# Expert softmaxes of all groups beside self-attention, a Gelu-only expert stage, and biases folded into the self-attention weights

**Profile.** One profiled execution on the slowest core, in us unless ns is written; L12 is line 12 of the kernel. 1 busy time (PEld: TensorE's weight loads), 2 busy tenths in 40 slices (PEclk: granted clock), 3 DMA queues, 4 the chain that ended last, 5 costly groups with the idle time before them and its releaser, 6 DMA issues. The chain is left out here.

```text
span 1001.1 us, 27644 instructions
## 1 busy us (share of the span) xinstructions
PE 876.3 (88%) x8072; PEld 576.6 (58%) x8074; DVE 706.9 (71%) x1999; ACT 721.3 (72%) x2021; POOL 367.0 (37%) x756
## 2 busy tenths in 40 slices
PE   6999999998688857899999999999999999793443
PEld 4777777776577732344444444777777777451121
DVE  3787787887688835655555543778777877687886
ACT  4888888887355514888998896888888888433555
POOL 3454464454677531001101002446545544431110
PEclk9999999999999967999999999999999999755555
DMA  6111111110000000000000000111111110000000
GB/s 211 39 37 31 42 31 37 37 37 28 1 1 0 1 1 1 1 2 1 1 2 1 1 2 11 36 39 31 37 37 37 37 31 23 2 0 1 1 21 21
DMA packets 23523, 22.71 MB, mean 23 GB/s; under 512 B 2224, under 2 KB 22960, under 8 KB 23344
## 3 DMA queue, kind: packets, MB, share of 16 engines
q1 hardware_dynamic: 23472, 22.06, 7.3%
HBM read 21.00 MB, written 1.05 MB: 22 GB/s over the span
## 5 line engine op out<-in xcount | busy, mean ns | idle before, releaser
L447 ACT ACTIVATE probs<-scores_ps,neg_max 128x257 f32<-128x257 f32 x512 | 236.0, 474 | 27.8 <-DVE neg_max L526 27.5
L526 DVE TENSOR_REDUCE neg_max<-scores_ps 128x1 f32<-128x257 f32 x512 | 184.1, 417 | 43.2 <-PE scores_ps L287 43.2
L295 PE MATMUL bank<-cols_first,probs 128*128 128x128 f32 x1024 | 147.4, 276 | 1.3 <-DVE x_all L560 1.3
L224 POOL TENSOR_SCALAR veps<-mv 128x1 f32<-128x1 f32 x96 | 21.3, 222 | 317.4 <-DVE mv L218 317.2
L1222 ACT ACTIVATE probs<-scores_ps 128x512 f32<-128x512 f32 x205 | 111.4, 616 | 22.8 <-PE scores_ps L1115 18.3
L295 PEld LDWEIGHTS bank<-cols_first,probs 128*128 128x128 f32 x1024 | 115.5, 141 | 19.4 <-issue 16.3
L287 PE MATMUL scores_ps<-kT,q_bd 32*128 32x257 f32 x1024 | 110.7, 429 | 2.0 <-ACT probs L447 0.2
L447 ACT ACTIVATION_READ_ACCUMULATOR probs<-scores_ps,neg_max 128x1 f32 x512 | 104.2, 204 | 0.0
L669 POOL TENSOR_TENSOR oH<-oT 128x256 f32<-128x256 f32 x32 | 23.3, 727 | 191.1 <-DVE oT L553 191.1
L545 DVE COPY v_key<-bank 128x256 f32<-128x256 f32 x128 | 54.3, 424 | 46.9 <-PE bank L274 29.5
L1115 PE MATMUL scores_ps<-xw,disp 32*128 32x512 f32 x410 | 85.2, 655 | 0.0
(11 more groups left out here) (209 smaller groups left out, 1973.0 us busy)
## 6 DMA issues: line engine op xcount, KB each, us to landing
ctxT<-in_ctx_main SPq DMA_DIRECT2D x128, 128.0 KB, 2.0
cols_last<-in_cols_last SPq DMA_DIRECT2D x1, 1057.5 KB, 10.0
x_all<-in_x SPq DMA_DIRECT2D x1, 960.0 KB, 7.2
cols_moe<-in_cols_moe SPq DMA_DIRECT2D x1, 769.0 KB, 7.7
cols_self<-in_cols_self SPq DMA_DIRECT2D x1, 646.0 KB, 8.2
out_x<-x_all SPq DMA_DIRECT2D x1, 512.0 KB, 3.0
out_x<-x_all SPq DMA_DIRECT2D x1, 384.0 KB, 2.6
cols_first<-in_cols_first SPq DMA_DIRECT2D x1, 371.5 KB, 2.9
```

The source lines that it names most:

```text
L295: mm = pe.transpose(PTB[k][:, (c % 2 * KB + kb) * P:(c % 2 * KB + kb + 1) * P], probs[:, b, c, kb * P:(kb + 1) * P], ident[:])
L447: nc.scalar.activation(probs[:, b, c, :], bank[c][:, 0:KM + 1], ACT.Exp, bias=neg_max[:, b, c:c + 1], scale=1.0, accum_out=row_sum[:, b, c ...
L526: dve.tensor_reduce(neg_max[:, b, c:c + 1], bank[c][:, 0:KM + 1], AX.X, ALU.max, negate=True).then_inc(s["mx_sb"], 1)
```

**Starting point.**

| | before |
|---|---|
| time, median of 3 runs | 1002.18 us (1000.67 to 1007.3) |
| the profiled execution's own time | 1002.88 us |
| its span in the trace | 1001.1 us |
| TensorE matmul busy | 876.3 us (88%) |
| VectorE busy | 706.9 us (71%) |
| ScalarE busy | 721.3 us (72%) |
| GpSimd busy | 367.0 us (37%) |

**Reference program.**

```python
# self-attention of layer 0, on layernorm(x)
qkv = x @ Wqkv + bqkv
q = q * cos + rotate_half(q) * sin
k = k * cos + rotate_half(k) * sin
probs = softmax(einsum('bhtd,bhsd->bhts', q, k) / sqrt(D), axis=-1)
x = x + einsum('bhts,bhsd->bhtd', probs, v) @ Wout + bout      # heads joined

# soft mixture of experts of layer 0, on layernorm(x)
xn = rms_norm(x, gamma_x)
se = rms_norm(slot_embeds, gamma_slot)
logits = einsum('bsd,etd->bset', xn, se)
dispatch = softmax(logits, axis=1)                 # over the 32 tokens of a batch
slots = einsum('bsd,bset->betd', xn, dispatch)
h = gelu(slots @ w1, approximate=False)            # 512 hidden features
combine = softmax(logits.reshape(b, s, e * t), axis=-1)   # over the 512 slots
x = x + einsum('bnd,bsn->bsd', h @ w2, combine)
```

**Patch.** The part of the expert stage that ends in the two softmaxes (tokens, logits, `combT`, `disp`) goes into self-attention's turns, one to four groups behind it, with the results of all 16 groups kept in SBUF. The logits with slots in rows are computed by matmul instead of by transposing; tokens are normalised by one step from their mean and variance, whose power runs on GpSimd. The dispatch probabilities are normalised on GpSimd, and the copies of the two transposed tables move from VectorE to ScalarE. The expert stage keeps x w1, the hidden products, Gelu, combination and w2, with a ring of six banks. The self-attention biases are folded into the projection weights: the transposed normalised tokens get 1 added, and each weight gets (bias - column sum) / 128, made at the end of the first cross-attention; rotary is then one instruction of 512 columns, and ScalarE reads the values straight from PSUM. The core of the diff:

```diff
-    rows = [[("x0_bo", D)], [("s_bv", D), ("s_bo", D)], [("x1_bo", D)]]
+    rows = [[("x0_bo", D)], [("s_ball", 5 * D), ("s_bo", D)], [("x1_bo", D)]]
...
-        xrT = sb("xrT", [P, 2, P])
...
-        disp = sb("disp", [P, 2, SLOTS])
...
+        xrT = sb("xrT", [P, G, P])
+        c_nmax, c_sum, c_rec = sb("c_nmax", [P, 1]), sb("c_sum", [P, G]), sb("c_rec_sb", [P, G])
+        combT = sb("combT", [P, G, SLOTS])
+        disp = sb("disp", [P, G, SLOTS])
...
+            def logits(g):
+                if isinstance(g, int) and g == 0:
+                    pe.wait_ge(s["seT_sb"], 1)
+                pe.wait_ge(s["m_xrT"], g + 1)
+                at_least(pe, "m_cT", g)
+                pe.matmul(LB[:, :], of_group(xrT, g), seT[:], start=True, stop=True).then_inc(s["m_lg_mm"], 1)
...
+            def logits_T(g):
+                if isinstance(g, int) and g == 0:
+                    pe.wait_ge(s["f_wmean"], 2)
+                pe.wait_ge(s["m_xrT"], g + 1)
+                at_least(pe, "m_dT", g - 1)
+                at_least(pe, "m_dsub", g)
+                for k in range(NK):
+                    mm = pe.matmul(DB[:, k * P:(k + 1) * P], seT[:, k * P:(k + 1) * P], of_group(xrT, g), start=True, stop=True)
+                mm.then_inc(s["m_lgT_mm"], 1)
...
+            def turn_comb(g):
+                pe.wait_ge(s["m_c"], g + 1)
+                for k in range(NK):
+                    mm = pe.transpose(LB[:, k * P:(k + 1) * P], comb[:, k * P:(k + 1) * P], ident[:])
+                mm.then_inc(s["m_cT_mm"], 1)
+            def turn_disp(g):
+                pe.wait_ge(s["m_d"], g + 1)
+                up_to(pe, "m_dsub", G, g + 2)
+                at_least(pe, "m_dT", g)
+                for k in range(NK):
+                    mm = pe.transpose(DB[:, k * P:(k + 1) * P], d_p[:, k * BG:(k + 1) * BG].rearrange("p b q -> p (b q)"), ident[:])
...
+            def body(g, par, near):
+                if near(1, 1):
+                    project(g + 1)
+                if near(-1):
+                    project_out(g - 1)
+                if near(-3):
+                    turn_comb(g - 3)
+                if near(-4):
+                    turn_disp(g - 4)
+                if near(-2):
+                    logits(g - 2)
+                if near(-2):
+                    logits_T(g - 2)
+                if near(1, 1):
+                    project_v(g + 1)
+                if near(0):
+                    turn_probs(g)
+                if near(-1):
+                    turn_tokens(g - 1)
+                if near(1):
+                    scores(g + 1)
+                if near(2, 2):
+                    turn_x(g + 2)
+                if near(0):
+                    values(g, par)
...
+                nc.scalar.activation(xnT[:], XB[:, 0:P], ACT.Copy, bias=1.0, scale=1.0).then_inc(s["ln_xnT"], 1)
...
+            def body(g, par, near):
+                if near(1, 2):
+                    norm_T(g + 1)
+                if near(-3):
+                    comb_exp(g - 3)
+                if near(-1):
+                    values_copy(g - 1)
+                if near(0):
+                    exps(g)
+                if near(-3):
+                    disp_exp(g - 3)
+                if near(-3):
+                    comb_copy(g - 3)
+                if near(-4):
+                    disp_copy(g - 4)
+                if near(0, 1):
+                    value_blocks(g, par)
+                if near(0):
+                    probs_copy(g)
+                if near(-1):
+                    tokens_copy(g - 1)
...
+        def self_rotary(dve, g):
+            dve.wait_ge(s["s_qk_mm"], g + 1)
+            dve.wait_ge(s["s_qk"], g)
+            dve.tensor_tensor(qk_rot[:].rearrange("p i q -> p (i q)"), QKB[:, :], rotary, ALU.mult).then_inc(s["s_kr"], 1)
...
+        def bias_sums(pe, part):
+            if part == 0:
+                pe.wait_ge(s["f_wab"], 1)
+                pe.wait_ge(s["kT_sb"], BG * G)
+                pe.wait_ge(s["v_sb"], BG * G)
+                pe.matmul(KVB[:, 0:4 * D], ones[:], w_all[:, 0:4 * D], start=True, stop=True).then_inc(s["w_sum"], 1)
+            else:
+                pe.wait_ge(s["w_dif"], 1)
+                pe.matmul(KVB[:, 0:D], ones[:], w_all[:, 4 * D:5 * D], start=True, stop=True).then_inc(s["w_sum"], 1)
+        def bias_rows(dve, part):
+            cols = slice(0, 4 * D) if part == 0 else slice(4 * D, 5 * D)
+            dve.wait_ge(s["w_sum"], part + 1)
+            dve.tensor_tensor(r_s["ball"][:, cols], r_s["ball"][:, cols], KVB[:, 0:cols.stop - cols.start], ALU.subtract).then_inc(s["w_dif"], 1)
+            if part:
+                dve.wait_ge(s["w_dif"], 2)
+                dve.scalar_tensor_tensor(out=w_all, in0=r_s["ball"], scalar=1.0 / D, in1=w_all, op0=ALU.mult, op1=ALU.add).then_inc(s["w_self"], 1)
...
+            def body(g, par, near):
+                if near(-1):
+                    differences(g - 1)
+                if near(-4):
+                    disp_differences(g - 4)
+                if near(0, 1):
+                    self_rotary(dve, g)
+                if near(-1):
+                    sums(g - 1)
+                if near(-2):
+                    update(g - 2)
+                if near(1, 2):
+                    ln_apply(dve, 1, g + 1)
+                if near(-2):
+                    token_stats(g - 2)
+                if near(-1):
+                    reciprocals(g - 1)
+                if near(-1):
+                    normalise(g - 1)
+                if near(-4):
+                    disp_sum(g - 4)
+                if near(-2):
+                    tokens(g - 2)
+                if near(-4):
+                    disp_rec(g - 4)
+                if near(2, 2):
+                    ln_stats(dve, 1, g + 2)
+                if near(-3):
+                    comb_max(g - 3)
+                if near(-3):
+                    disp_max(g - 3)
+                if near(0):
+                    maxes(g)
...
+            def disp_out(g):
+                pool.wait_ge(s["m_drec"], g + 1)
+                at_least(pool, "m_dT_mm", g)
+                pool.tensor_tensor(d_p, d_e, d_rec[:].unsqueeze(2).broadcast_to([P, NK * BG, S]), ALU.mult).then_inc(s["m_d"], 1)
...
+            def body(g, par, near):
+                if near(-2):
+                    token_scale(g - 2)
+                if near(0, 1):
+                    key_blocks(pool, g)
+                if near(2, 2):
+                    ln_pow(pool, 1, g + 2)
+                if near(-4):
+                    disp_out(g - 4)
+                if near(-1):
+                    add_bias(pool, 1, g - 1, r_s["bo"])
+                if near(1, 1):
+                    self_rotate(pool, g + 1)
+                if near(1, 1):
+                    query_blocks(pool, g + 1)
...
-        RING = bank[0:4] + [bank[6]]
...
+        RING = bank[0:4] + [bank[6], KVB]
...
-        def moe_act(act, turn=None):
...
-                if near(1):
-                    comb_exp(g + 1)
-                if near(2):
-                    norm_T(g + 2)
-                if near(1):
-                    disp_exp(g + 1)
-                if near(0):
-                    gelu(g, 0)
-                if near(2):
-                    logits_copy(g + 2)
-                if near(0):
-                    gelu(g, 1)
-                if g == G - 1:
-                    xattn_act(act, 1, "x")
-                if near(0):
-                    gelu(g, 2)
-                if g == G - 1:
-                    xattn_act(act, 1, "q")
-                if near(0):
-                    gelu(g, 3)
+                for k in range(NK):
+                    if near(0):
+                        gelu(g, k)
...
```

More of the change, by code:

```diff
@@ L88, in perceiver @@
         w_s = {n: part[f"s_{n}"] for n in ("wq", "wqr", "wk", "wkr", "wv", "wo")}
-        b_s = {n: part[f"s_{n}"] for n in ("bq", "bqr", "bk", "bkr")}
-        r_s = {n: part[f"s_{n}"] for n in ("bv", "bo")}
+        w_all = packs["cols_self"][:, 0:5 * D]
+        rotary = packs["cols_self"][:, 6 * D:10 * D]
+        r_s = {n: part[f"s_{n}"] for n in ("ball", "bo")}
         gam_x, gam_s = part["gam_x"], part["gam_s"]
@@ L376, in body @@
                     q_proj(g + 1)
+                elif l == 0 and cur:
+                    bias_sums(pe, 0)
                 if cur:
@@ L389, in body @@
                     kv(g + 1, 1)
+                elif l == 0 and cur:
+                    bias_sums(pe, 1)
                 if cur:
@@ new lines, in turn_disp @@
+            def turn_disp(g):
[4 more added lines that the diff above has]
+                    mm = pe.transpose(DB[:, k * P:(k + 1) * P], d_p[:, k * BG:(k + 1) * BG].rearrange("p b q -> p (b q)"), ident[:])
+                mm.then_inc(s["m_dT_mm"], 1)
+            if turn == -2:
+                pe.wait_ge(s["w_rest"], 16 * NW_REST)
+                turn_x(0)
+                return
@@ L831, in body @@
[L831 to L839, removed]
+                if near(0):
```

(108 more changed lines are left out.)

461 lines of the change are left out of this document (159 added, 302 removed).

**Predicted.** Old expert groups were taken as bound by ScalarE, the new ones by TensorE; self-attention's VectorE and TensorE were both nearly full. Terms -57 + 44 + 18 - 40 + 6, about -29 us, gave 973 us, range 952 to 997.

**Effect.** Change in run time: -0.88%.

The changed kernel takes 993.52 us (median of 8 runs, 991.59 to 999.22), the one before 1002.74 us (8 runs): a ratio of 0.9912, 95% interval [0.9896, 0.9929]. That is 9.2 us less, where 29 were forecast. The profiled execution took 992.82 us, its span is 991.0 us, 10.1 us under that of before.

A forecast was written before the change was run, and what follows sets the result against it.

The forecast's parts named there:

- 16 expert groups: Expert stage: 3.3 us less TensorE work takes a group from 14.55 to about 11 us, so 57 us less.
- first four turns: Self-attention while the pipeline fills: no term; the prediction priced only twelve full turns and four that drain.
- full turns: Self-attention: a turn goes from about 5.6 to 9.3 us with waits, so twelve cost 44 us more.
- drain: End of self-attention: four turns that only drain the softmaxes cost about 18 us more.
- run-in: Entry of the expert stage, between the two pipelines: some 40 us before the change, taken off the time.
- biases and hand-overs: Folding of the self-attention biases and the first hand-over: 6 us more.
- The danger that was named: Self-attention's longer turn as a four-engine ring: hand-overs make it 12 us, twelve turns cost 32 more, kernel about 1005 us.

**Why the forecast was right in direction and three times too large.**

The gain is small because the change moves work rather than removing it. The expert stage without its softmaxes (below, the Gelu stage) took 176.9 us from its first Gelu to its last, where it had taken 227.0: 50.1 us less. The stretch ahead of it, from self-attention's first softmax Exp to the first Gelu, grew from 125.5 to 163.9 us. Self-attention has one such Exp in each of its 16 turns, so the parts of the forecast's sum can be read from the starts of the same instructions in both traces (whose spans differ by 10.1 us, the medians by 9.2):

| term of the sum | forecast | measured |
|---|---|---|
| 16 expert groups, first to last Gelu | -57 | -50.1 |
| first four turns, Exp 1 to Exp 5 | no term | +15.6 |
| full turns, Exp 5 to Exp 15 | +44 (twelve turns) | +31.5 (ten; the others stand in the next row) |
| last turn, drain and run-in, Exp 15 to first Gelu | -22 (+18 - 40) | -8.7 |
| biases and hand-overs, before the first Exp and after the last Gelu | +6 | +1.6 |
| sum | -29 | -10.1 |

The last term is within what a trace varies by: in three runs of kernels that are alike up to the first Exp, it began at 263.8, 265.8 and 268.3 us.

- **The run-in and the drain: the step that failed with nothing to offset it, 13 us.** The forecast took off 40 us that the expert stage needed ahead of its first Gelu (the run-in), and put 18 us for four turns that only finish the softmaxes of the last groups (the drain). Both were mis-sized. From the 15th Exp to the first Gelu were 42.2 us (348.53 to 390.70), of which some 6 were a turn's own at the old pace, so 36 us could go and not 40. All of it is replaced by 33.5 us (396.30 to 429.77): a last turn of 8.9 us and 24.6 us of drain, not 18. In the drain the copies of one transposed table, one a turn, follow each other after 7.3, 5.0, 4.7 and 2.5 us, and no engine is full: from 412 to 424 us TensorE is busy 8.5 us of 12 and VectorE 6.7, at a clock of 1.00. That its length is one of hand-overs from engine to engine is the reading of these rows; no run changed the drain.
- **The first four turns: a term that was put at nothing, 15.6 us.** The sum prices twelve full turns and four that drain, and holds nothing for the turns in which the pipeline fills. They took 39.5 us against 24.0 (9.1, 10.7, 10.5 and 9.3 us), with a granted clock of 0.64 from 260 to 280 us and 0.83 in the next 20 us, where it had been 1.00. About half of it goes with the order of the new turn: with all work in, but rotary a turn ahead of the scores, they took 32.1 us. The other half isn't split.
- **The full turn: a good figure from wrong parts.** 9.3 us was forecast and 9.09 measured, but VectorE was busy 8.2 us of it (forecast 7.9) and TensorE 7.8 (8.6). The old turn was 5.96 us and not 5.6, so a full turn costs 3.13 us more, not 3.7. That the turns from Exp 1 to Exp 15 came to +47.1 beside a forecast of +44 is luck: the term that was left out and the one that was too large nearly cancel.
- **The new order is part of that price.** With all of the added work left out, the turns still took 8.49 us and the kernel 966.9 us. Where TensorE had its full clock (0.98 to 1.00) they took 7.7 to 8.0 us, where the clock was 0.82 to 0.83 they took 9.2 to 9.4. With rotary, in that same kernel, a turn ahead of the scores, the clock stayed at 1.00, and it was 6.90 us a turn and 948.7 us. Both are single runs.
- **The expert stage: 7 us too much.** The forecast took 3.3 us of TensorE's work off an old group of 14.55 us and wrote "about 11", so 16 groups gave 57 us. But 14.55 - 3.3 is 11.25, and the new pace is 11.27 us (twelve groups, 449.66 to 584.86 us): the rounding alone makes 4 us. The old pace was 14.41 us (eleven groups, 423.23 to 581.77 us), which makes 2 more. The edges of the stage cancel: 16 times 3.14 us is 50.2. TensorE does bind the new stage, as was said: ScalarE waits for it 37.8 us of 140 (440 to 580 us), where it had waited 17.2 of 160. But TensorE's 3.3 us alone don't make the gain. With only the two table loads and a one-column Exp per group put back on ScalarE, the Gelu stage lasted 206.1 us and the kernel took 1027.3 us: 29 of the 50 us come back with the table switches, and no run splits the other 21.
- **The danger that was named** was a ring through the four engines at 12 us a turn. A turn of 9.1 us, in whose rows the hand-overs follow each other almost without a gap, is what came, and the engines' own work is nearly as long. With all work in, putting rotary a turn ahead left the time at 993.3 us and the turn at 9.19; three VectorE passes less (2.05 us a turn) left it at 995.5 us, with 1.5 us a turn of new waits of VectorE for TensorE; GpSimd's token scale left out (1.7 us in its chain) gave 12.6 us and 8.41 us a turn, with TensorE and VectorE then busy 94 and 95%; 0.65 us a turn of TensorE's work less, with rotary ahead, gave 4.3 us.

So what is shown: the gain is the Gelu stage without table switches and without the softmax work (50 us); what gives back 39 us is that work in self-attention's turns, the edges of its pipeline, and an order that by itself, without the work, makes the turn 2.5 us longer, of which about 1.9 us stand at TensorE's full clock. The work and the order don't add: with the work in, mending the order left the time where it was, within an interval of some 3.5 us to either side. Which single hand-over holds the full turn is open. Each of the three shortenings of the full turn (VectorE's passes, the token scale, TensorE's blocks) gave back less than was taken; a kernel that shortens the token scale, the order and TensorE's part together wasn't tried.

**What to carry to other kernels.**

When work moves from one stage into another's turns, price the first and last turns as well as the steady one, each from its own rows: here the turns that fill the pipeline cost 15.6 us that had no term, and run-in and drain were off by 13, in a result of 10. Keep the decimals of a rate that is multiplied by 16: a rounding of 0.25 us was 4 us of the sum. A turn that passes through four engines can have several chains of nearly equal length; leave out one suspect at a time, since 90% busy is no proof (three of VectorE's passes were worth nothing). Keep functions of different tables in different stages: switching them in every group cost 29 us of the Gelu stage.

**What the runs showed of the hardware.**

- A VectorE instruction on SBUF data can last three times as long beside GpSimd. The normalised tokens (128x128, scalars per partition) took 1.05 us in the changed kernel, starting 0.06 us behind GpSimd's 128x512 key blocks and ending 0.07 us behind them. In the kernel with rotary ahead, where no such GpSimd instruction runs beside it, the same instruction took 0.35 us:

```profile
L1090 DVE TENSOR_SCALAR xr<-x_all,m_mv_sb,m_rn_sb x7: 346/346/347, 323.9 to 379.3; 128x128 f32 x6, 128x128 f32<-128x128 f32 x1
```

  Not every one does: in the same kernel VectorE's sum over 512 columns took 0.69 us beside the same key blocks, no longer than its maxima over as many columns before the change (0.68 us):

```profile
348.01 1.04 POOL L1169 TENSOR_TENSOR s_kbd_sb<-s_qkT,cols_self 128x512 f32<-128x512 f32 x1
348.05 0.69 DVE L1064 TENSOR_REDUCE s_sum_sb<-s_e 128x16 f32<-128x512 f32 x1
```

  The Trainium skill says in "GPSIMD Engine Reference", section Specifications, that GpSimd's SBUF interfaces are shared with VectorE and contend with VectorE instructions in a two-port mode or with two SBUF inputs. The trace shows such a lengthening, of 0.7 us; which of the two cases the normalised tokens are, no row shows.
- A table load took 1.283 us in every row, and the next Exp began 1.29 us after the load had begun (591.99 and 593.28 us before the change); the load itself began 0.02 us behind the end of the Gelu ahead of it. The Trainium skill gives, in "ScalarE: Activation LUTs", section What ACT_TABLE_LOAD costs, 1283 ns for the load, which agrees, and about 2.66 us for a whole switch, which no row here shows; the measurement decides.
- TensorE's granted clock was low in stretches in which TensorE waited, not where it had most to do: 0.64 from 260 to 280 us, with matmuls busy 13.9 of 20 us, and 1.00 from 340 to 360 us with 17.5. In the turns without the added work it went with the order of the instructions alone: 0.82 and 1.00 in turns that follow each other in the order of the change, 1.00 from 280 to 360 us with rotary a turn ahead.
